# Edge messages of a graph network: one chunk at a time, or two with grouped products

### Which function is being tuned?

```python
s0 = x0[sender]                       # 4096 edges x 128
s1 = x1[sender]                       # 4096 x 128 x 3
y0 = edge_attrs[:, 0:1]
y1 = edge_attrs[:, 1:4]
p1 = w1 * s0 * y0
p2 = (w2 * s0)[:, :, None] * y1[:, None, :]
p3 = w3[:, :, None] * s1 * y0[:, None, :]
p4 = w4 * jnp.einsum('eum,em->eu', s1, y1) / SQRT3
m0 = jnp.concatenate([p1, p4], axis=-1)
m1 = jnp.concatenate([p2, p3], axis=1)
msg0 = jax.ops.segment_sum(m0, receiver, num_segments=num_nodes)
msg1 = jax.ops.segment_sum(m1, receiver, num_segments=num_nodes)
...
```

### Which lines change?

The loops of TensorE and ScalarE step by pairs of chunks. TensorE gathers two chunks, makes the fp32 products of the two chunks before, then their four split products. ScalarE makes two of the three `ysel` planes, GpSimd the third. VectorE writes the last sum of the dot product into a PSUM bank and reads it from there. The residual is no longer multiplied with the identity: ScalarE copies `xs` to the two banks near the end of the loop. The first four chunks keep their three planes on ScalarE and the sum in SBUF. Left out of the diff are the two new semaphores.

```diff
@@ -405,6 +406,12 @@
 
             for c in y0_by_pool:
                 times_y0(c)
+            def weigh_last(c):
+
+                pool.wait_ge(scattered, c - UNROLL + 1)
+                pool.tensor_scalar(ysel[c % UNROLL][:, 2, :], oh[:, c, :].bitcast(f32),
+                                   cols[:, C_Y + 4 * c + 3:C_Y + 4 * c + 4], None, ALU.mult).then_inc(ysel_pool, 1)
+
             for c in range(EC - 1):
 
                 b = c % UNROLL
@@ -413,6 +420,9 @@
                                    ALU.subtract).then_inc(ac_left, 1)
                 if c < len(y0_late):
                     times_y0(y0_late[c])
+                if c % 2 and 3 <= c < EC - 2:
+                    weigh_last(c + 1)
+                    weigh_last(c + 2)
             root(5)
             root(6)
 
@@ -498,7 +508,7 @@
                 if not first:
                     act.wait_ge(scattered, c - UNROLL + 1)
                 one = oh[:, bass.ds(c, 1), :].rearrange("p a n -> p (a n)").bitcast(f32)
-                for m in range(3):
+                for m in range(3 if first else 2):
                     last = act.activation(ysel[k][:, m, :], one, ACT.Copy, scale=y_of(c, m + 1))
                 last.then_inc(ysel_ready, 1)
 
@@ -552,12 +562,15 @@
             first_product(3, 3)
             weigh(3, 3, True)
             rounded(1, 1)
-            rounded(2, 2)
             with act.Fori(1, EC // UNROLL) as i:
-                for k in range(UNROLL):
-                    first_product(i * UNROLL + k, k)
-                    weigh(i * UNROLL + k, k, False)
-                    rounded(i * UNROLL + (k - 1), (k - 1) % UNROLL)
+                for k in range(0, UNROLL, 2):
+                    for n in (k, k + 1):
+                        first_product(i * UNROLL + n, n)
+                    for n in (k - 2, k - 1):
+                        rounded(i * UNROLL + n, n % UNROLL)
+                    for n in (k, k + 1):
+                        weigh(i * UNROLL + n, n, False)
+            rounded(EC - 2, (EC - 2) % UNROLL)
             def round_l2w2(j):
 
                 act.activation(l2w2_hi[j % 4][:, :], l2w2[:, j, :], ACT.Copy).then_inc(l2w2_rounded, 1)
@@ -566,6 +579,10 @@
             act.wait_ge(prod_ready, 20)
             round_l2w2(0)
             round_l2w2(1)
+            for g in (1, 0):
+                if g == 0:
+                    act.wait_ge(prod_ready, EC)
+                act.activation(P[4 + g][:, 0:256], xs[:, g * 256:g * 256 + 256], ACT.Copy).then_inc(xs_laid, 1)
             act.wait_ge(scattered, EC - 1)
             act.activation(msg[:, :, :], P[6][:, :].rearrange("p (b n) -> p b n", b=4), ACT.Copy).then_inc(msg_act, 1)
             act.wait_ge(bd_done, 1)
@@ -816,12 +833,13 @@
                 dve.tensor_tensor(p[:, 0:2, :], g[:, 0:128].unsqueeze(1).broadcast_to([128, 2, 128]),
                                   w[:, 0:2, :], ALU.mult)
                 dve.wait_ge(t_steps, 2 * c + 1)
-                dve.scalar_tensor_tensor(out=t[:, :], in0=g[:, 384:512], scalar=y_of(c, 3), in1=t[:, :],
+                whole = t[:, :] if first else P[4][:, k * 128:(k + 1) * 128]
+                dve.scalar_tensor_tensor(out=whole, in0=g[:, 384:512], scalar=y_of(c, 3), in1=t[:, :],
                                          op0=ALU.mult, op1=ALU.add).then_inc(t_steps, 1)
                 dve.tensor_tensor(p[:, 2:5, :], g[:, 128:512].rearrange("p (m u) -> p m u", m=3),
                                   w[:, 2:3, :].broadcast_to([128, 3, 128]), ALU.mult).then_inc(ac_ready, 1)
                 dve.wait_ge(t_steps, 2 * c + 2)
-                dve.tensor_tensor(p[:, 5, :], t[:, :], w[:, 3, :], ALU.mult).then_inc(prod_ready, 1)
+                dve.tensor_tensor(p[:, 5, :], whole, w[:, 3, :], ALU.mult).then_inc(prod_ready, 1)
 
             dve.wait_ge(y0_in, len(y0_in_mlp) + len(y0_by_dve))
             dve.wait_ge(y0_pool, Y0_B)
@@ -1079,11 +1097,12 @@
                 pe.matmul(P[k][:, :], gsel[c // (EC // 2)][:, c % (EC // 2), :], xup_lo[:, :],
                           start=False, stop=True).then_inc(gathered, 1)
 
-            def scatter(c, k):
-
+            def scatter_bd(c, k):
 
                 p, first, last = prod[k], c == 0, c == EC - 1
                 pe.wait_ge(ysel_ready, c + 1)
+                if c >= UNROLL:
+                    pe.wait_ge(ysel_pool, c - UNROLL + 1)
                 pe.wait_ge(prod_ready, c + 1)
                 pe.matmul(P[7][:, 0:384], p[:, 0, :], ysel[k][:, :, :].rearrange("p m n -> p (m n)"),
                           start=first, stop=last, skip_group_check=True)
@@ -1091,6 +1110,10 @@
                               skip_group_check=True)
                 if last:
                     d.then_inc(bd_done, 1)
+
+            def scatter_ac(c, k):
+
+                p, first, last = prod[k], c == 0, c == EC - 1
                 if last:
                     for q in range(4):
                         pe.matmul(P[0][:, q * 128:(q + 1) * 128], p[:, 1 + q, :], oh[:, c, :].bitcast(f32),
@@ -1116,20 +1139,34 @@
             for k in range(2, UNROLL):
                 gather_hi(k, k)
                 gather_lo(k, k)
-            for c in range(EC + LAG):
-                if c == LAG:
-                    pe.wait_ge(*taken(EC - 3))
-                    for g in range(2):
-                        pe.matmul(P[4 + g][:, 0:256], ident[:, :], xs[:, g * 256:g * 256 + 256], start=True, stop=False,
-                                  skip_group_check=True)
-                    pe.wait_ge(*taken(EC - 1))
-                if UNROLL <= c < EC:
-                    pe.wait_ge(gsel_ready, c + 1)
-                    pe.wait_ge(prod_ready, c - UNROLL + 1)
-                    gather_hi(c, c % UNROLL)
-                    gather_lo(c, c % UNROLL)
-                if c >= LAG:
-                    scatter(c - LAG, (c - LAG) % UNROLL)
+            def gather(c):
+
+                pe.wait_ge(gsel_ready, c + 1)
+                pe.wait_ge(prod_ready, c - UNROLL + 1)
+                gather_hi(c, c % UNROLL)
+                gather_lo(c, c % UNROLL)
+
+            pe.wait_ge(*taken(EC - 1))
+            for c in range(0, EC, 2):
+                pair = [(c, c % UNROLL), (c + 1, (c + 1) % UNROLL)]
+                if c == 0:
+                    for n, k in pair:
+                        scatter_bd(n, k)
+                        gather(n + UNROLL)
+                    for n, k in pair:
+                        scatter_ac(n, k)
+                elif c + 2 < EC:
+                    for n, k in pair:
+                        if n + UNROLL < EC:
+                            gather(n + UNROLL)
+                    for n, k in pair:
+                        scatter_bd(n, k)
+                    for n, k in pair:
+                        scatter_ac(n, k)
+                else:
+                    for n, k in pair:
+                        scatter_bd(n, k)
+                        scatter_ac(n, k)
 
             pe.wait_ge(msg_act, 1)
             for j in range(4):
@@ -1138,6 +1175,7 @@
             last.then_inc(msgT_mm, 1)
 
             pe.wait_ge(wo_ready, 1)
+            pe.wait_ge(xs_laid, 2)
             pe.wait_ge(msgT_act, 2)
             planes = ((7, 1, 0, 0), (4, 2, 1, 3), (5, 2, 2, 3), (6, 2, 3, 3))
             def plane(n):
```

More of the change, by code:

```diff
@@ L241, in gnn_stack @@
         gsel_ready, oh_ready, ysel_ready = sem("gsel_ready"), sem("oh_ready"), sem("ysel_ready")
+        ysel_pool = sem("ysel_pool")
         y0_in, y0_pool = sem("y0_in"), sem("y0_pool")
@@ L246, in gnn_stack @@
             sem("msg_act"), sem("msgT_mm"), sem("msgT_dve"), sem("msgT_act"))
-        wo_ready, bd_done, l1_mm = sem("wo_ready"), sem("bd_done"), sem("l1_mm")
+        wo_ready, bd_done, l1_mm, xs_laid = sem("wo_ready"), sem("bd_done"), sem("l1_mm"), sem("xs_laid")
         relu2_ready, cnt_ready, un_ready, relu3_ready = (
```

### What does the profiler show before the change?

How to read it: one execution, slowest core, us unless ns; L and a number is a source line. 1 busy time by engine, 2 the same in 40 slices (tenths; PEclk the granted TensorE clock), 3 DMA queues, 4 the chain that set the end, 5 groups by cost and what they waited for, 6 DMA issues and landing times.

```text
span 166.5 us, 3323 instructions
## 1 busy us (share of the span) xinstructions
PE 160.0 (96%) x955; PEld 117.7 (71%) x957; DVE 129.4 (78%) x313; ACT 119.8 (72%) x312; POOL 100.6 (60%) x94
## 2 busy tenths in 40 slices
PE   7999999998999999989999999999999999999993
PEld 2247793735889999756667777777777787899751
DVE  1668949996398789657999999999999956656431
ACT  3174567867898778879779999999999962277101
POOL 3395095598998699488786777767777631000000
PEclk9999999999999999999999999999999999999999
DMA  5999999991999700000000580000000000000001
GB/s 133 318 402 360 419 429 429 413 357 42 370 401 292 250 16 0 4 0 0 0 2 2 130 374 4 0 0 0 0 4 0 0 0 0 4 0 0 4 0 63
DMA packets 5163, 21.73 MB, mean 131 GB/s; under 512 B 797, under 2 KB 1565, under 8 KB 3358
## 3 DMA queue, kind: packets, MB, share of 16 engines
q1 hardware_dynamic: 5054, 21.44, 34.3%
q10 hardware_dynamic: 96, 0.12, 0.3%
HBM read 21.30 MB, written 0.26 MB: 129 GB/s over the span
## 4 chain that ended last, share of the span: by engine, by line
PE 87%; ACT 5%; POOL 3%; DVE 2%; issue 1%; ACTq 0%
PE bank L1088 11%; PE bank L937 7%; PE bank L1050 7%; PE bank L977 5%; PE bank L1189 4%; PE bank L1103 4%; PE bank L1075 4%; PE bank L1079 4%; PE bank L1100 4%; PE bank L1090 4%; PE bank L955 3%; ACT tpw L438 3%; PE bank L917 2%; PE bank L1035 2%; POOL ac_lo L412 2%; PE bank L1037 2%
## 5 line engine op out<-in xcount | busy, mean ns | idle before, releaser
L412 POOL TENSOR_TENSOR ac_lo<-prod,ac_hi 128x512 fp32r<-128x512 f32 x31 | 40.0, 1290 | 14.1 <-ACT ac_hi L532 14.1
L502 ACT ACTIVATE ysel<-oh,cols 128x128 f32 (+1 forms) x96 | 31.2, 392 | 0.0
L1088 PE MATMUL bank<-ysel,prod 128*128 128x384 f32 x64 | 25.8, 485 | 0.0
L375 POOL TENSOR_SCALAR tpw<-tpw,cols 128x256 f32<-128x256 f32 x21 | 24.1, 1162 | 0.3 <-ACT tpw L438 0.3
L532 ACT ACTIVATE ac_hi<-prod 128x512 fp32r<-128x512 f32 x31 | 19.5, 627 | 2.6 <-DVE prod L821 2.1
L344 POOL TENSOR_TENSOR rstd<-ve,neghalf 128x1 f32<-128x1 f32 x5 | 3.1, 614 | 28.8 <-DVE ve L616 28.8
L1090 PEld LDWEIGHTS bank<-oh,prod 128*128 128x128 f32 x64 | 12.1, 190 | 8.5
L438 ACT ACTIVATE tpw<-bank 128x512 f32<-128x512 f32 x29 | 15.5, 601 | 3.5 <-PE bank L937 3.2
L824 DVE TENSOR_TENSOR prod<-tdot,tpw 128x128 f32<-128x128 f32 x32 | 17.8, 555 | 0.0
L1050 PEld LDWEIGHTS bank<-hT,w 128*128 128x128 f32 x128 | 16.3, 191 | 1.6 <-ACT hT L444 0.4
L821 DVE TENSOR_TENSOR prod<-bank,tpw 128x384 f32<-128x384 f32 x32 | 17.3, 541 | 0.0
(11 more groups left out here) (182 smaller groups left out, 367.0 us busy)
## 6 DMA issues: line engine op xcount, KB each, us to landing
w<-in_w SPq DMA_DIRECT2D x8, 1024.0 KB, 20.3
l2w<-in_l2w SPq DMA_DIRECT2D x2, 2048.0 KB, 8.5
wqk<-in_wqk SPq DMA_DIRECT2D x2, 1024.0 KB, 7.0
src_i<-in_srow SPq DMA_DIRECT2D x2, 1024.0 KB, 6.0
wv<-in_wv SPq DMA_DIRECT2D x1, 1024.0 KB, 10.0
wout<-in_wout SPq DMA_DIRECT2D x1, 1024.0 KB, 13.8
brow<-in_brow SPq DMA_DIRECT2D x1, 512.0 KB, 11.4
xs<-in_x SPq DMA_DIRECT2D x1, 256.0 KB, 3.8
```

Source lines behind the costliest of these rows:

```text
L375: pool.tensor_scalar(tpw[:, c, 128:384], tpw[:, c, 128:384], cols[:, C_Y + 4 * c:C_Y + 4 * c + 1], None, ALU.mult).then_inc(y0_pool, 1)
L412: pool.tensor_tensor(ac_lo[b][:, :], prod[b][:, 1:5, :].rearrange("p q u -> p (q u)"), ac_hi[b][:, :], ALU.subtract).then_inc(ac_left, 1)
L502: last = act.activation(ysel[k][:, m, :], one, ACT.Copy, scale=y_of(c, m + 1))
L1088: pe.matmul(P[7][:, 0:384], p[:, 0, :], ysel[k][:, :, :].rearrange("p m n -> p (m n)"), start=first, stop=last, skip_group_check=True)
```

### How long did it take before?

| | |
|---|---|
| time, median of 3 runs (lowest to highest) | 167.57 us (167.16 to 167.81) |
| the profiled execution, its own time | 168.22 us |
| its span in the trace | 166.5 us |
| TensorE busy | 160.0 us (96%) |
| VectorE busy | 129.4 us (78%) |
| ScalarE busy | 119.8 us (72%) |
| GpSimd busy | 100.6 us (60%) |
| granted TensorE clock over the span | 1.00 |

### Did it help?

The kernel now needs 1.7% more time.

The changed kernel takes 170.81 us, the median of 4 runs (169.94 to 171.16), against 167.37 us before (167.16 to 167.81), the median of 4 runs as well, one more than in the table above. The ratio is 1.017, with a 95% interval of 1.013 to 1.021: slower by about 2.8 us (the medians alone lie 3.4 us apart, at the edge of that interval). The profiled execution took 170.96 us, its span is 168.4 us.

A forecast was written before the change was run, and what follows sets the result against it. GpSimd was to become the bound, 3.7 us a pair against TensorE's 3.59: 86.9 + 50.8 = 137.7 us against 135.03. Of up to 2.6 us it took 2.2, 167.57 + 2.2 about 169.8; predicted 169.6 us, range 166.8 to 171.2.

The forecast's parts named there:

- The price of the plane: GpSimd's new 128-column ysel plane in the loop: 0.58 us from start to start.
- GpSimd's sum: GpSimd from the end of chunk 3's subtraction: 28 x 0.58 + 27 x 1.28 = 50.8 us to the last one's end.
- No lead to live on: Loop's start: TensorE already waits for GpSimd there, whose subtractions of chunks 2 and 3 end at 86.9 us.
- the plain sum: Loop's end: GpSimd's last subtraction ends at 137.7 us, against TensorE's 135.03 before; up to 2.6 us later.
- The trim: Loop's end: starts and overlaps of instructions may trim some tenths, so 2.2 us taken instead of up to 2.6.
- Grouping saves TensorE nothing: TensorE in the loop: no gap between neighbouring fp32 and split products that grouping could close; 3.59 us a pair.
- The residual off TensorE gives nothing: Two residual multiplications, 1.02 us, leave TensorE where it waits for GpSimd anyway; the end is not shortened.
- The sum in PSUM "only follows TensorE's pace": VectorE's last product read from PSUM instead of SBUF: follows TensorE, does not shorten the end by itself.
- The waits at the loop's start: Other side: plane at 0.50 us or less, TensorE bound, start waits shrink by reordering; about 167.0 us; faster by over 0.5%: 0.17.

### Why was the prediction right, and where its steps were not?

Forecast were 169.6 us, slower than 167.57, for one reason: GpSimd would take over as the last engine of the loop. Measured are 170.81 us against 167.37, a ratio of 1.017. The reason held. The main cause of the outcome is GpSimd's new work, the third `ysel` plane of the last 28 chunks. With it a pair of chunks takes 3.66 us on GpSimd where TensorE needs 3.59, and from the end of its fourth subtraction to the end of the last GpSimd needs 50.5 us. Before, TensorE took in the last subtraction 48.1 us after the fourth had ended (86.9 to 135.03 us). With all planes back on ScalarE and the rest of the change kept, the ratio fell from 1.017 to 1.004; with the plane alone added to the old order it was 1.022.

- **The price of the plane.** It was taken as 0.58 us from start to start, from the same multiplication on 256 columns and a comparison that writes bf16 on 128. The chain shows 1.16 us for two. Right, but for the last two planes, which took 1.52 us.
- **GpSimd's sum.** From the end of the fourth subtraction, 50.8 us were forecast to the end of the last. It went from 86.37 to 136.86 us, 50.5 us. That this is so close is partly luck, as two errors cancel: 27 subtractions took 33.8 us and not 34.6 (1.25 us each and not 1.28), and 28 planes took 16.7 us and not 16.2.
- **No lead to live on.** Right as a condition: GpSimd was what TensorE waited for at the loop's start. Before, it then waited 14.1 us for ScalarE; now it works without a gap from its first subtraction on, and its last result comes when all its work is done. The pace alone is the smaller part of the loss, though: 3.66 against 3.59 us over 13 pairs is 0.9 us. Most of the rest of the 2.5 us is made at the loop's end, which the plain sum contains and the forecast did not name. There GpSimd still has two planes and a subtraction to do, 1.52 + 1.25 = 2.8 us, while TensorE before the change took in its last two subtractions 1.32 us apart (133.71 and 135.03 us), with no gathers left. With planes in every second pair only, GpSimd was idle again in mid-loop, and 0.5 us were still lost at this end.
- **The trim.** The sum came to 137.7 us, 2.7 us after TensorE's 135.03. It was written as 2.6, cut to 2.2 for "starts and overlaps", which gives 169.8 us, and put down as 169.6. Nothing was trimmed: the stretch from the first subtraction to the last group of products grew by 2.5 us, and the ratio says 2.8. This term was too small; the plain sum was the better number.
- **Grouping saves TensorE nothing.** Right: 3.59 us a pair, twice the 1.79 us of before, back to back in both.
- **The residual off TensorE gives nothing.** 1.02 us of products lay where TensorE waits anyway. Consistent with the runs, as the best kernel without them and without planes on GpSimd is level (1.000) and not faster, but no run moved them alone.
- **The sum in PSUM "only follows TensorE's pace".** Wrong, and the step that failed. With the pair order alone, the sum in SBUF and planes on ScalarE, the kernel took 172.80 us, ratio 1.030, and with the sum in PSUM and the residual copied 168.93, ratio 1.004. The residual isn't in mid-loop, and the difference arose there: four chunks took 7.80 us against 7.16. VectorE's product of two SBUF operands lasts until GpSimd's subtraction is done, and TensorE waits for the product. This piece of the change therefore carries the pair order. The forecast had put it at nothing, and was spared by luck, only because it was made together with the order.
- **The waits at the loop's start.** Should the plane have been cheap, I had put 167.0 us, by waits that shrink. Wrong too: without planes on GpSimd the kernel took 168.93 us, over the 168.02 of before. The pair order made a new wait of 1.4 us there, for chunk 3's product ahead of a gather. With fp32 products of chunk 2 put ahead of that gather the ratio went from 1.004 (1.001 to 1.007) to 1.000 (0.997 to 1.002). With the planes on GpSimd the same edit gave nothing that can be measured (1.015 against 1.017, intervals overlap), so this part is hidden in the changed kernel.

The page "SBUF — State Buffer" of the Trainium skill, section "Who interferes with whom", says that a VectorE instruction with two SBUF inputs and a GpSimd instruction that reads SBUF exclude each other for the whole instruction, and that whichever starts first blocks the other. For this product the traces agree: with the pair order alone it started at 110.93 us, 0.1 us after GpSimd's subtraction, and took 1.35 us instead of 0.27; with one operand in PSUM it took 0.28 us beside a busy GpSimd (at 104.08 us in the changed kernel). As to who blocks whom, the rows of a plane further below do not follow the order of their starts.

### What carries over to other kernels?

An engine that shows idle time in a loop has room only for what fits in its time per step, and a part that exceeds the pace by 2% makes it the last; then add up its work from the moment at which it was last waited for, up to its last result, as it can't win back what it was behind there. Read the end of the loop and not its middle alone: an engine that is a little too slow shows no wait until its lead is used up, and there the engine that it serves may take shorter steps. Where VectorE and GpSimd work side by side, look at the maximum of VectorE's two-operand products beside their minimum, before moving waits or order around them.

### What did the runs show of the hardware?

VectorE's 128x128 product took 276 ns at least and up to 1164 ns in the kernel before, for the same work; these were the shortest and the longest of 32 (minimum, median, maximum):

```profile
L824 DVE TENSOR_TENSOR prod<-tdot,tpw x32: 276/550/1164, 78.7 to 134.3; 128x128 f32<-128x128 f32 x32
```

It also goes the other way. In the changed kernel VectorE started a subtraction of two SBUF operands while GpSimd made the last two planes, which took 1.54 us together instead of 1.19 as in mid-loop:

```profile
134.07 1.54 POOL L412 TENSOR_SCALAR ysel<-oh,cols 128x128 f32<-128x128 f32 x2
...
134.46 0.68 DVE L858 TENSOR_TENSOR l2w_lo<-l2w,l2w_hi 128x512 fp32r<-128x512 f32 x1
```

With planes in every second pair only, VectorE's subtraction came later, at 135.01 us, after the two last planes, and these took 1.18 us together. That agrees with the overlap as the cause of the 0.35 us; no run moved this subtraction alone.

With the plane alone added to the old order, the last plane was recorded as starting 0.1 us before VectorE's subtraction:

```profile
137.22 1.16 POOL L412 TENSOR_SCALAR ysel<-oh,cols 128x128 f32<-128x128 f32 x1
...
137.32 0.68 DVE L849 TENSOR_TENSOR l2w_lo<-l2w,l2w_hi 128x512 fp32r<-128x512 f32 x1
```

It was the plane that took longer, 1.16 us instead of 0.64, while VectorE took 0.68 us, as it does where GpSimd is idle (0.68 us at 134.80 us in the kernel before). So the recorded starts do not always tell which of the two is held up.

On GpSimd, multiplying by a per-partition scalar took 0.58 us from start to start on 128 columns, while a subtraction of two tensors took 1.25 us on 512: by the column, the operation with one tensor was the dearer one (4.5 against 2.4 ns, whatever is fixed in an instruction included).
